# Experts over seven head pairs, their weighted rows added in DRAM

**Trace summary.** How to read it: one execution, slowest core, us unless ns; L and a number is a source line. 1 busy time by engine, 2 the same in 40 slices (tenths; PEclk the granted TensorE clock), 3 DMA queues, 4 the chain that set the end, 5 groups by cost and what they waited for, 6 DMA issues and landing times.

```text
span 1103.9 us, 16510 instructions
## 1 busy us (share of the span) xinstructions
PE 955.6 (87%) x5540; PEld 818.4 (74%) x5540; DVE 693.6 (63%) x1413; ACT 390.4 (35%) x1135; POOL 413.9 (37%) x387
## 2 busy tenths in 40 slices
PE   3878798999899999989998997787659689999997
PEld 3656686888798788968887875565448578887786
DVE  5778666545554554466455566666466867655687
ACT  2334421443243234324432431330325545553221
POOL 3100540343145024404531075375120576662770
PEclk9988988999999899999999998998868689999999
DMA  5000130562165036405531332122056146685441
GB/s 194 34 1 11 40 90 1 147 185 84 33 185 174 26 92 187 137 1 161 181 103 33 101 116 70 45 71 74 0 211 262 52 144 181 183 150 120 141 141 39
DMA packets 63333, 115.91 MB, mean 105 GB/s; under 512 B 9489, under 2 KB 36242, under 8 KB 63250
## 3 DMA queue, kind: packets, MB, share of 16 engines
q1 hardware_dynamic: 47890, 77.06, 21.4%
q0 software_dynamic: 15360, 37.77, 13.5%
HBM read 88.57 MB, written 26.22 MB: 104 GB/s over the span
## 4 chain that ended last, share of the span: by engine, by line
PE 68%; DVE 18%; issue 5%; ACT 4%; DMA 2%; POOL 2%; DVEq 0%; POOLq 0%; ACTq 0%
PE bank L620 13%; PE bank L674 8%; PE bank L707 6%; PE bank L682 5%; PE bank L1013 5%; PE bank L730 4%; PE bank L870 3%; PE bank L1026 3%; PE bank L772 2%; PE bank L845 2%; PE bank L696 2%; DVE pbd L1549 2%; PE bank L775 2%; PE bank L848 2%; PE bank L851 2%
## 5 line engine op out<-in xcount | busy, mean ns | idle before, releaser
L485 POOL DMA_INDIRECT room<-xn_rows,idx x128 | 120.0, 938 | 352.1 <-PE bank L664 296.8
L568 POOL DMA_INDIRECT xn<-xn_rows,row_of x80 | 86.2, 1078 | 42.8 <-PE bank L1003 28.6
L674 PE MATMUL bank<-xgT,room 128*128 128x192 f32 x512 | 97.2, 335 | 0.0
L674 PEld LDWEIGHTS bank<-xgT,room 128*128 128x128 f32 x512 | 90.0, 196 | 5.1
L1484 DVE TENSOR_TENSOR masked<-bank,causal 128x256 f32<-128x256 f32 x128 | 53.5, 420 | 60.4 <-PE bank L730 60.0
L492 POOL DMA_INDIRECT room<-y_rows,row_i x64 | 64.9, 1015 | 35.6 <-issue 20.8
L1162 ACT ACTIVATE th<-bank 128x512 f32<-128x512 f32 x32 | 19.1, 598 | 156.3 <-PE bank L620 156.3
L1013 PE MATMUL bank<-wres,room 128*128 x320 | 67.7, 335 | 5.6 <-ACT room L1260 5.6
L1440 DVE COPY y_sb<-bank 96x512 f32<-96x512 f32 x64 | 43.9, 687 | 41.0 <-PE bank L682 41.0
L682 PE MATMUL bank<-room,hT_s 128*96 128x256 f32 x256 | 67.2, 386 | 0.3 <-DVE hT_s L1435 0.3
L845 PE MATMUL bank<-v_sb,masked 128*128 128x128 f32 x256 | 50.9, 286 | 19.1 <-DVE masked L1484 13.6
(11 more groups left out here) (297 smaller groups left out, 2549.5 us busy)
## 6 DMA issues: line engine op xcount, KB each, us to landing
room<-in_w SPq DMA_DIRECT2D x64, 384.0 KB, 3.8
y_rows<-y_sb SPq DMA_DIRECT2D x64, 192.0 KB, 2.2
wres<-in_w SPq DMA_DIRECT2D x4, 2560.0 KB, 19.6
y_rows<-room SPq DMA_DIRECT2D x80, 128.0 KB, 2.7
wvg_sb<-in_wvg SPq DMA_DIRECT2D x8, 512.0 KB, 5.9
wqks_sb<-in_wqks SPq DMA_DIRECT2D x8, 384.0 KB, 5.7
wst<-in_wsw SPq DMA_DIRECT2D x8, 384.0 KB, 3.2
xn_rows<-xn SPq DMA_DIRECT2D x2, 1024.0 KB, 11.6
```

The lines of the kernel that those rows point to most:

```text
L485: g.indirect_dma_start(xg[0:HC, n % RING, h, :], None, xn_rows, bass.IndirectOffsetOnAxis(ap=idx[0:HC, 2 * n + h:2 * n + h + 1], axis=0)). ...
L568: g.indirect_dma_start(bx[:, n % RX, :], None, xn_rows1, bass.IndirectOffsetOnAxis(ap=row_of[:, n:n + 1], axis=0)).then_inc(s_bx[n % RX], 16)
L674: last = mm(GU[:, gu * CAP:(gu + 1) * CAP], wex[:, n % RING, w:w + P], xgT[:, n % 2, k, :], start=k == 0, stop=k == KD - 1)
```

**Old kernel.**

| | before |
|---|---|
| median of 3 runs | 1110.58 us (1108.67 to 1114.84) |
| profiled execution, its own time | 1105.66 us |
| its span | 1103.9 us |
| mean granted TensorE clock | 0.938 |
| PE busy | 955.6 us (87%) |
| DVE busy | 693.6 us (63%) |
| POOL busy | 413.9 us (37%) |
| ACT busy | 390.4 us (35%) |
| chain that ended last | PE 68%, DVE 18%, issue 5%, ACT 4% |

**Computes.**

```python
xn = _layernorm(x)
# attention of layer 0: two scans over time for each head
hk = hk * g_t[:, :, None, :] + k_t[..., None] * p_t[:, :, None, :]
okT = einsum('bhk,bhkm->bhm', q_t, hk);  pvT = softmax(okT)
hv = hv * g_t[..., None] + p_t[..., None] * v_t[:, :, None, :]
ovT = einsum('bhm,bhmv->bhv', pvT, hv)
# experts of layer 0
probs = softmax(xn @ gate_w.T);  topk_w, topk_idx = top_k(probs, 8)
combine = (one_hot(topk_idx, 64) * topk_w[..., None]).sum(axis=1)
for e in range(64):
    h = silu(xn @ w13[e][:128].T) * (xn @ w13[e][128:].T)
    out += combine[:, e][:, None] * (h @ w2[e].T)
x = x + attention(xn) + out
```

**Modification.** The 66 expert steps are cut into two parts each (part 0: gather, transposes, gate, up, activation; part 1: down, scaling, add) and dealt over 107 tiles of pairs 1 to 7. Each token's row in `xn_rows` now carries its 64 probabilities, so that a gathered row brings its weight with it. VectorE scales each expert's rows as it takes them from PSUM, and GpSimd adds them by an indirect DMA to `y_sum` in DRAM, which pair 0 fills with zeros. The whole sum is loaded once and added in the last pair. GpSimd's power stands at tile 2 of a pair, ahead of its gathers, and not behind those of tile 7. Unused places of a list point to rows of zeros of their own.

```diff
-FIRST_EXPERT_PAIR, FIRST_COMBINE_PAIR = 1, 6
+FIRST_EXPERT_PAIR, LAST_EXPERT_TILE = 1, 12
+WX = D + E0
 def expert_steps():
-    places = [(p, s) for p in range(FIRST_EXPERT_PAIR, FIRST_COMBINE_PAIR) for s in range(2 * TT)
-              if s not in ((0, 3) if p == FIRST_COMBINE_PAIR - 1 else (0, 3, 6))]
-    return {place: i for i, place in enumerate(places)}
+    tiles = [(p, s) for p in range(FIRST_EXPERT_PAIR, NP) for s in range(2 * TT)]
+    tiles = tiles[1:len(tiles) - 2 * TT + LAST_EXPERT_TILE]
+    n = 2 * (E0 + 2)
+    parts = {tile: [] for tile in tiles}
+    for j in range(n):
+        parts[tiles[j * len(tiles) // n]].append((j // 2, j % 2))
+    return parts
...
# SyncE: zeros and probabilities in pair 0, no store of expert rows, one load at the end
-                        sp.wait_ge(s_ye, e + 2)
-                        rows = y_rows[e * CAP:(e + 1) * CAP, :]
-                        sp.dma_start(rows.rearrange("(h p) d -> p h d", h=2), y_sb[0:HC, e % 2, :, :]).then_inc(s_yst[e % 2], 16)
+            sp.dma_start(y_sum[0:T, :].rearrange("(p c) d -> p (c d)", p=P), zeros).then_inc(s_zero, 16)
...
+            sp.dma_start(xn_rows[0:T, D:WX].rearrange("(c p) e -> p c e", p=P), prob[:]).then_inc(s_probd, 16)
...
+            sp.wait_ge(s_ys, 1 + E0)
+            for i in range(RING):
+                sp.wait_ge(s_yst[i], 32 * (E0 // RING))
+            sp.dma_start(moe, y_sum[0:T, :].rearrange("(c p) d -> p c d", p=P)).then_inc(s_moe, 16)
...
# GpSimd
-            def gather_results(t, k):
-                if t >= 2 and k % 4 == 0:
-                    pool.wait_ge(s_cadd, TOP0 * (t - 2) + k + 5)
-                g.indirect_dma_start(yg[:, t % 2, k, :], None, y_rows,
-                                     bass.IndirectOffsetOnAxis(ap=row_i[:, t, k:k + 1], axis=0)
-                                     ).then_inc(s_yg[2 * (t % 2) + k // 4], 16)
+            def add_results(n):
+                pool.wait_ge(s_ye, n + 2)
+                if n:
+                    pool.wait_ge(s_yst[(n - 1) % RING], 32 * ((n - 1) // RING + 1))
+                for h in range(2):
+                    g.indirect_dma_start(y_sum, bass.IndirectOffsetOnAxis(ap=idx[0:HC, 2 * n + h:2 * n + h + 1], axis=0),
+                                         y_sb[0:HC, n % RING, h, :], None, compute_op=ALU.add).then_inc(s_yst[n % RING], 16)
...
                 for s in range(2 * TT):
-                    i = pair.step(s)
-                    if i is not None and i + RING - 1 < E0:
-                        gather_tokens(i + RING - 1)
-                    if pair.combine and s == 0:
-                        for k in range(TOP0):
-                            gather_results(4 * (pair.off - FIRST_COMBINE_PAIR), k)
+                    if s == 2:
+                        power(pair)
                     if s == 3:
                         split_lo(wvg_sb, wvg_hi, wvg_lo, pair.at(2, 2))
                     if s == 5 and not pair.last:
                         split_lo(wqks_sb, wqks_hi, wqks_lo, pair.at(2, 3))
-                    if s == TT - 1:
-                        power(pair)
-                if pair.combine:
-                    for q in range(1, 4):
-                        for k in range(TOP0):
-                            gather_results(4 * (pair.off - FIRST_COMBINE_PAIR) + q, k)
+                    for i in pair.steps(s, 0):
+                        if i + RING - 1 < E0:
+                            gather_tokens(i + RING - 1)
+                    for i in pair.steps(s, 1):
+                        if i >= 3:
+                            add_results(i - 3)
+                if pair.last:
+                    add_results(E0 - 1)
                 scale_wo(pair)
...
# TensorE (ScalarE and VectorE are split in the same way)
-                    i = pair.step(s)
-                    if i is not None and i >= 2:
-                        down_s(i - 2)
-                    if i is not None and 1 <= i <= E0:
-                        gate_up_s(i - 1)
+                    for i in pair.steps(s, 0):
+                        if 1 <= i <= E0:
+                            gate_up_s(i - 1)
+                    for i in pair.steps(s, 1):
+                        if i >= 2:
+                            down_s(i - 2)
...
# VectorE
+            def keep_weights(n):
+                dve.wait_ge(s_T, n + 1)
+                V.tensor_copy(slot_w[0:HC, n % 4, :].unsqueeze(2), xg[0:HC, n % RING, :, D + n:D + n + 1]).then_inc(s_keep, 1)
             def expert_y(n):
                 dve.wait_ge(s_ys, n + 2)
-                dve.wait_ge(s_yst[n % 2], (n // 2 + 1) * 16)
-                V.tensor_copy(y_sb[0:HC, n % 2, :, :], YB[0:HC, :].rearrange("p (h d) -> p h d", h=2)).then_inc(s_ye, 1)
+                if n >= RING:
+                    dve.wait_ge(s_yst[n % RING], n // RING * 32)
+                dve.wait_ge(s_keep, n + 1)
+                for h in range(2):
+                    last = V.tensor_scalar(y_sb[0:HC, n % RING, h, :], YB[0:HC, h * D:(h + 1) * D],
+                                           slot_w[0:HC, n % 4, h:h + 1], 0.5, ALU.mult, ALU.mult)
+                last.then_inc(s_ye, 1)
...
-                    if pair.combine and c >= 3:
-                        add_results(c - 3, 1)
-                    if pair.off == 1:
-                        if c == 0:
-                            link(V.tensor_copy(fits[:], prob[:]))
-                        slot_weights(c, 1)
...
                 if pair.last:
                     root_mean_square(pair, 1)
+                    dve.wait_ge(s_moe, 16)
+                    dve.wait_ge(s_gD, pair.taken(pair.use("wo", 3))[1])
+                    link(V.tensor_tensor(acc[:], acc[:], moe, ALU.add))
                     normalise(pair, 1)
```

More of the change, by code:

```diff
@@ L79, in __init__, with steps @@
         self.first, self.last = off == 0, off == NP - 1
[L80 to L85, removed]
+        self.experts = off >= FIRST_EXPERT_PAIR
+    def steps(self, s, part):
+        return [i for i, p in STEP_AT.get((self.off, s), ()) if p == part]
     def at(self, per, k):
@@ L120, in build @@
 def build(nc, x, wqks, wvg, wo, gnw, gate0, w0, wqkv, wsw, gate1, w1, out):
-    xn_rows = nc.dram_tensor("xn_rows", (T, D), F32, kind="Internal").ap()
-    y_rows = nc.dram_tensor("y_rows", (JUNK + 1, D), F32, kind="Internal").ap()
+    xn_rows = nc.dram_tensor("xn_rows", (T + CAP, WX), F32, kind="Internal").ap()
+    y_sum = nc.dram_tensor("y_sum", (T + CAP, D), F32, kind="Internal").ap()
     xn_rows1 = nc.dram_tensor("xn_rows1", (T, D), F32, kind="Internal").ap()
@@ L184, in build @@
         fits = sb0("fits", TT, E0)
-        row_i = sb0("row_i", TT, 8, dt=I32)
+        token_m = sb0("token_m", TT)
         over_p = sb0("over_p", 1)
@@ L209, in build @@
         sc16 = sb0("sc16", 16)
-        room = sb0("room", RING * (WROW + 2 * D))
+        room = sb0("room", RING * (WROW + 2 * WX))
+        slot_w = sb0("slot_w", 4, 2)
         wex = room[:, 0:RING * WROW].rearrange("p (r n) -> p r n", r=RING)
-        xg_room = room[:, RING * WROW:RING * (WROW + 2 * D)]
+        xg_room = room[:, RING * WROW:RING * (WROW + 2 * WX)]
         xg = xg_room.rearrange("p (r h d) -> p r h d", r=RING, h=2)
         xgT = sb0("xgT", 2, KD, CAP)
-        yg = room[:, 0:2 * TOP0 * D].rearrange("p (a b d) -> p a b d", a=2, b=TOP0)
+        moe = room[:, 0:TT * D].rearrange("p (c d) -> p c d", c=TT)
         eT = sb0("eT", T)
@@ L232, in build @@
         oT = sb0("oT", 2, T)
-        y_sb = sb0("y_sb", 2, 2, D)
+        y_sb = sb0("y_sb", RING, 2, D)
         sil_s = sb0("sil_s", 2, CAP)
         hT_s = sb0("hT_s", 2, CAP)
+        empty, spare = (sil_s[:, i, 0:P] for i in range(2))
         ranks = [buf[:, 0:12 * E0].rearrange("p (c e) -> p c e", e=E0) for buf in
@@ L282, in build @@
             s_gfull s_gD s_gA s_e s_eb s_rT s_sc s_mask s_out s_okD s_oA s_st s_stc s_sub s_pv s_th s_ms s_pw s_on
-            s_att s_chosen s_rank s_slot s_xnd s_zero s_rowhot s_colhot s_list0 s_colid s_idx s_flag s_flagi
-            s_T s_Te s_gus s_sl s_hs s_ys s_ye s_cadd s_w8
+            s_att s_chosen s_rank s_slot s_xnd s_zero s_rowhot s_colhot s_list0 s_colid s_idx s_flag s_flagi s_prob s_probd s_keep s_moe
+            s_T s_Te s_gus s_sl s_hs s_ys s_ye s_w8
             s_qkv s_qkve s_qms s_qpw s_thw s_wvv s_t3 s_t3e s_rqk s_done s_gates s_tick s_wh s_wl s_xh s_xl
@@ L290, in build @@
          s_ms, s_pw, s_on, s_att, s_chosen, s_rank, s_slot, s_xnd, s_zero, s_rowhot, s_colhot, s_list0, s_colid, s_idx,
-         s_flag, s_flagi, s_T, s_Te, s_gus, s_sl, s_hs, s_ys, s_ye, s_cadd, s_w8,
+         s_flag, s_flagi, s_prob, s_probd, s_keep, s_moe, s_T, s_Te, s_gus, s_sl, s_hs, s_ys, s_ye, s_w8,
          s_qkv, s_qkve, s_qms, s_qpw, s_thw, s_wvv, s_t3, s_t3e, s_rqk, s_done, s_gates, s_tick, s_wh, s_wl, s_xh, s_xl,
@@ L296, in build @@
         s_xg = [sem(f"s_xg{i}") for i in range(RING)]
-        s_yst = [sem(f"s_yst{i}") for i in range(2)]
-        s_yg = [sem(f"s_yg{i}") for i in range(4)]
```

(124 more changed lines are left out.)

7 lines of the change are left out of this document (removed).

**Estimate beforehand.** TensorE was taken to bound the kernel, unevenly, with idle time in the last two pairs. Net 29 + 5 - 3 - 7 = 24 us gained gave 1086 us, 1070 to 1103 in 8 of 10 cases.

**Outcome.** Run time went down by 2.8%.

| | before | after |
|---|---|---|
| median | 1109.62 us (4 runs, 1107.56 to 1114.84) | 1079.37 us (4 runs, 1076.48 to 1083.16) |
| ratio, 95% interval | | 0.9722 [0.9672, 0.9773] |
| profiled execution, span | 1105.66, 1103.9 us | 1081.75, 1080.0 us |
| mean granted TensorE clock | 0.938 | 0.949 |
| PE / DVE / POOL busy | 955.6 / 693.6 / 413.9 us | 940.4 / 667.7 / 545.1 us |

What follows compares the result with a forecast made beforehand.

Steps and rivals of the forecast that it cites:

- about 29 us in 160: Last two pairs, some 160 us: TensorE's idle time above an expert stretch's level, filled by moved experts' matmuls; gain 29 us.
- perhaps 5 us: First expert pair, 87 to 205 us: of TensorE's 15.6 us idle, perhaps 5 us come back without the slot weights.
- GpSimd has the room: Over seven pairs: GpSimd can take 128 indirect adds of about 1 us each, some 130 us more.
- The forecast's way to the other side: 107 tiles lose 0.3 us each, GpSimd hands tokens over late: 32 us lost, not 7; end waits 6 us; about 1117 us.
- A small copy of weights per expert: Added work listed beside the indirect adds, a small copy for each expert, with no time given.
- 7 us, because a tile with half a step hides less: Tiles with half a step: less of the wait between scores, mask and product hidden than with a whole step; loss 7 us.
- About 3 us at the end, and a wait for the load: End of the kernel: adding the sum costs about 3 us, plus a wait for its load.

Runs made afterwards that it cites:

- the last two runs: Indirect adds left out, experts' part missing from the output: against the kernel with whole steps at the old places, 1076.63 us; against the changed kernel, 1070.35 us.

**Why the prediction was right in its time, and wrong in a step.**

The forecast was 1086 us, 1070 to 1103, faster with a chance of 0.86. Measured were 1079.4 us, a ratio of 0.9722 to the kernel before. Direction and range held. The reason that carried the sum didn't, and it was luck that the sum came out near: a term of 29 us that isn't there stood for gains that the sum had left out.

**Main cause of the measured outcome.** The time is gained because the old way of summing the experts' results is gone: the slot weights (VectorE's search in pair 1 for the weight of each token and expert), VectorE's weighted adds and GpSimd's gathers of results in the last two pairs. With that work gone, the steps left at their old places and GpSimd's indirect adds left out too, the kernel took 1076.6 us, 0.9761 [0.9687, 0.9835] of the kernel before; that is most of the 2.8%. In the traces pairs 1 to 7 fall from 693.8 to 657.0 us by it: 14.9 us in pair 1, 11.3 in pair 6, 5.5 in pair 7 and 5.1 in pairs 2 to 5 together. The waits of TensorE for VectorE in the kernel before show why, first two of pair 1, then two of pair 6 (line, releaser, us in total, times, longest):

```profile
PE bank L730 <- DVE masked L1484: 5.2, 4, 2.0
PE bank L772 <- DVE ok L1509: 2.0, 1, 2.0
...
PE bank L845 <- DVE masked L1484: 6.5, 6, 4.1
PE bank L620 <- DVE gT L1571: 5.0, 1, 5.0
```

In the kernel with that work gone the four are 1.5 us, none, 3.8 and 1.2 us. The shares of the single pieces in the last two pairs weren't measured apart, and the stores of experts' rows went with them.

GpSimd's 128 indirect adds, put in place of the old work, would eat all of it: with them at the old places the kernel took 1135.8 us (1.0271). Dealing the steps over seven pairs makes most of their cost go away: the dealt kernel takes 0.9722 [0.9672, 0.9773] with adds and 0.9704 [0.9629, 0.9778] without, a difference that the intervals don't resolve, and in the traces 664.1 and 652.6 us in pairs 1 to 7. So the traces add up as 36.8 us for the old work, 4.4 us for the dealing by itself, less 11.5 us for the adds, 29.7 us in all.

**The step that failed: "about 29 us in 160" for idle time of the last two pairs that the experts' matmuls would fill.** I took that idle time as room for matmuls. With all adds left out, dealing the steps over seven pairs was worth 6.3 us by the medians and 4.4 us in the traces. The idle time of the last two pairs (43.4 us before) fell to 33.1 us when only the old sum's work was taken away and no step was moved, and it is 33.0 us in the changed kernel (27.2 us in the dealt one without adds). It was the work of the old sum on VectorE and GpSimd that had held TensorE up. The two pairs also last 181.3 us and not some 160, so that by the forecast's own rule the term would have been about 33 us, further off still.

**Slot weights, "perhaps 5 us": mis-sized.** They were 17.8 us of VectorE in pair 1. Pair 1 took 14.9 us less without them, at unchanged places. Of this 5.1 us is idle time of TensorE, which is what the term was about; 9.8 us is shorter busy time of the same 562 matmuls, at a granted clock of 1.00 and not 0.91. The sum had no term for the clock. It was readable: the forecast's row of 87 to 205 us had 0.90, and pair 1 by itself, 118.7 to 229.3 us, had 0.91. Two slices of it in the kernel before:

```profile
127.00:137.00 10.00, 7.33 (x43) 6.79 (x42) 8.09 (x17) 3.20 (x8) 8.56 (x7) 0.83 0.19 51
137.00:147.00 10.00, 9.00 (x40) 8.23 (x41) 5.77 (x12) 1.44 (x4) 5.75 (x5) 0.66 0.33 94
```

TensorE was busy 7.3 of 10 us, and in the 10 us behind them the granted clock was 0.66. TensorE's two levels are 1.2 and 2.4 GHz, so most of that second slice ran at the lower one.

**"GpSimd has the room": wrong as said.** The average was right (545.1 us busy in a span of 1080.0), the order wasn't. The 128 adds were forecast at about 1 us each, by the gathers' row, some 130 us; they took 191.0 us. A gather costs GpSimd about 0.95 us and an add about 1.45 us (medians), each with 0.30 us to the next, so an expert's four take 2 x 1.25 + 2 x 1.75 = 6.0 us, where the kernel before had a step each 4.3 us within a loop. On top, an add waits for the landing of the expert before: 36.1 us of GpSimd in 17 waits with the steps at the old places, 32.9 us in 15 in the changed kernel. What stands behind in GpSimd's order then comes late. Two runs show it: with steps at the old places TensorE waited 25.8 us for gathers and once 11.4 us for a split of weights. And GpSimd's power (the -1/2 power of the mean squares, which VectorE's normalisation waits for) moved back behind the adds of tile 7 gave 1122.1 us, 43 us more. The power first is thus a needed part of the change and not a detail; the forecast gave it no term. The forecast's way to the other side did name four indirect DMAs per expert in one order, with half steps as the other part of a loss of 32 us; in the traces the dealt adds cost 11.5 us. The Trainium skill says in DMA: Bandwidth & Descriptors, section SWDGE vs HWDGE vs iDMA, that accumulation during a DMA is to be had only from GpSimd. By that the adds couldn't have been moved to SyncE's queue; no run here tried it.

**"A small copy of weights per expert": put at nothing.** The 64 copies took VectorE 17.9 us, as much as the slot weights that they replace (17.8 us), and the scaling 11.6 us more than the copy that it replaces. They stand in the tiles of all steps and not in pair 1 alone. VectorE is busy 25.9 us less as a whole.

**"7 us, because a tile with half a step hides less": not seen.** Without adds, TensorE's idle time in pairs 2 to 5 together was 24.0 us with whole steps at the old places and 24.9 us with half steps dealt (2312 and 2108 matmuls), and with the adds whole steps over the same 107 tiles gave the same time as half steps (0.9704 against 0.9722). The losses that are there are in pairs 3 and 6 of the changed kernel (97.4 and 100.7 us against 90.5 and 92.1 without adds), with waits of 3.6 and 5.3 us for gathers and granted clocks of 0.95 and 0.97. With adds and whole steps these two pairs took 91.0 and 93.7 us, without such waits, but the other five took 1.6 to 3.2 us more than in the changed kernel, so the time was the same.

**"About 3 us at the end, and a wait for the load": the size fits, the wait doesn't.** The chain of waits of the changed kernel from the last scaled rows on:

```profile
752.45 1.42 POOL y_sum L510
753.88 0.30 issue
754.18 3.31 DMA y_sum<-y_sb,idx
...
759.96 3.40 DMA y_sum<-y_sb,idx
...
763.45 5.65 DMA room<-y_sum
...
769.12 2.30 DVE acc L1577
```

These are two landings one behind the other, the load, and 2.3 us for the addition. TensorE waited 8.9 us for the last normalisation, against 7.2 us before. The kernel at the old places without adds, where no add is left to land, shows the same wait:

```profile
PE bank L695 <- DVE xn L1472: 9.2, 1, 9.2
```

So the end cost about 2 us, the addition on VectorE, and the landings and the load cost TensorE nothing beyond it. Ending the steps four tiles earlier didn't shorten this wait (9.2 us), and cost 16 us as a whole by the medians and 19.5 us in the traces of pairs 1 to 7, as it packed the steps closer.

**Open.** Why a granted clock of below 1.00 appears in one pair and not in its neighbour with the same work wasn't isolated (with the steps at the old places and no adds, pair 2 had 1.00 and pair 3 had 0.98, with 578 matmuls each). The traces show only that it goes along with the waits. And the last two runs took the adds' waits and traffic away together with GpSimd's time for them; of the 61 us that the adds cost at the old places in the traces (718.1 less 657.0 us in pairs 1 to 7) 39 us is idle time of TensorE and 22 us longer busy time of the same matmuls, but how they divide among the three stays open.

**What to carry to other kernels.**

- Idle time of the bounding engine in a stretch isn't room until the trace says what ended its waits. Here it was the side engines' own work: taking that away was worth 36.8 us in the traces of pairs 1 to 7, and filling the gap 4.4 us. More than half of the 36.8 us (21.5 us) was shorter busy time of TensorE at a higher granted clock, so a stretch's clock belongs in the sum as well as its idle time.
- Before work is moved to a side engine, count what one step costs there, issue gaps included, against the time between steps at their densest, not against the span; add the waits for landings, and then see what stands behind it in that engine's order and is waited for. A short operation with a waiter (here the power) goes first.
- Spacing is a parameter of its own: the same adds cost 61 us of pairs 1 to 7 in the traces at one step for each 4.3 us tile (5.1% of the time by the ratios, 1.0271 less 0.9761), and 11.5 us when dealt over 107 tiles (by the ratios 0.2%, which their intervals don't tell from nothing). Spacing that was 4% closer gave back 16 us.

**What the runs showed of the hardware.**

An indirect DMA that adds into DRAM (96 rows of 1 KB) holds GpSimd longer than a gather of 96 rows. Its line in the changed kernel (duration in ns, min/median/max, and the time from the instruction's start to the landing in us):

```profile
L510 POOL DMA_INDIRECT y_sum<-y_sb,idx x128: 1406/1447/3465, 149.8 to 760.0; - x128
...
DMA to landing us min/median/max: 3.2/3.4/6.6
```

So the instruction's 1.45 us isn't the transfer: the data has landed 3.4 us after its start, about 2 us behind its recorded end. The Trainium skill, Perfetto Trace Analysis, section DMA Instruction — SWDGE (GPSIMD), says that the recorded end is that of the descriptors and not of the data; the trace agrees, with an end at 1.45 us and a landing at 3.4 us. The gathers of the changed kernel have medians of 0.96 us and 3.0 us. An order of adds in which each waits for the last one's landing is paced by both.

And of the 23.9 us between the two spans 15.2 us is shorter busy time of the same 5540 matmuls. It goes with the granted clock: taken over the whole span, an estimate from the two means, 6.2% of 1103.9 us is 68.4 us before and 5.1% of 1080.0 us is 55.1 us after, 13.3 us less.
